# The gate work that rides on an LSTM's rounds: weights by DMA, products over five steps, ratios on VectorE

### What does this kernel compute?

```python
x = x + _L0_cond_ref(x, cond_1024)
x = x + _L1_cond_ref(x, cond_1024, Wx, Wh, b)         # LSTM, 1024 steps in sequence
x = x + _L2_cond_ref(x, cond_1024, W_f, b_f, W_i, b_i, W_h, b_h)
x = x + _L3_cond_ref(x, cond_1024, Wx, Wh, b)         # LSTM again
...
# _L2_cond_ref
forget_gate = sigmoid(einsum('bsd,hd->bsh', input_seq, W_f) + b_f)
input_gate = sigmoid(einsum('bsd,hd->bsh', input_seq, W_i) + b_i)
gate_sum = forget_gate + input_gate + EPS
forget_norm = forget_gate / gate_sum
input_norm = input_gate / gate_sum
candidate = einsum('bsd,hd->bsh', input_seq, W_h) + b_h
new_info = input_norm * candidate
# then cumulative sums over the sequence from log(forget_norm) and new_info
```

### What does the change do?

The chunk's weights come by three DMA transfers, one for each gate, issued when the round before has had its last gate read; they replace GpSimd's copy. The 12 products, before four each at steps 2, 3 and 4 of a round (counted from 0), are now 3, 3, 2, 2 and 2 at steps 0 to 4. ScalarE reads two gates after step 4 and the third after step 5. The sum, the reciprocal and the three products of the ratios are all on VectorE, in four pieces: sum and 32 columns of reciprocal before step 5, 48 before step 6, 48 before step 7, and the three products at the round's end.

```diff
@@ -42,7 +42,8 @@
 LATE = T * B // AB - 1
 RPB = AB // UB
 EARLY = LATE - 2
-GATES_AT = ((0, 2), (0, 3), (1, 0))
+Z_AFTER = (0, 3, 6, 8, 10, 12)
+TURNS = ((0, 32), (32, 80), (80, AB))
 
 
 RUNS = ((0, 3, 1), (0, 0, 3), (NF, 3, 1), (NF, 0, 3))
@@ -273,7 +274,7 @@
                                "gates_a tr_a pre_a g_a pr_a c_a tc_a hi_a h_a "
                                "gates_b tr_b to_b pre_b preo_b g_b pr_b c_b tc_b hi_b h_b xadd "
                                + " ".join(f"wh{k}" for k in range(wh_there, NC))
-                               + (" z chunk fic fi1 gsum rec inorm ninfo stored tw cw next" if front else ""))
+                               + (" z chunk0 chunk1 chunk2 fic gsum rec ci ninfo stored tw cw next" if front else ""))
         sbt = lambda n, shape, dt=F32: ctx.enter_context(nc.sbuf_tensor(tag + n, shape, dt))
         pst = lambda n: ctx.enter_context(nc.psum_tensor(tag + n, [P, 512], F32))
         M = NF * B
@@ -324,7 +325,6 @@
         if front:
             Z = pst("Z")
             FIC, GS, NORM = sbt("FIC", [P, 3, AB]), sbt("GS", [P, AB]), sbt("NORM", [P, 2, AB])
-            EPS = sbt("EPS", [P, AB])
             turned = first.banks[1:] + second.banks[1:] + [first.pre, second.pre, tanhs_c, Z]
         assert first.o[1] == second.gif[0]
         first.pre_o, pre_o_and_gif, o_and_gif = second.pre[:, 0:M], second.pre[:, 0:4 * M], (first.o[0], second.gif[1])
@@ -376,8 +376,16 @@
                     sp.dma_start(BR[part:part + 1, j, :], BP[j:j + 1, part, :]).then_inc(s["biasp"], 16)
             sp.wait_ge(s["biasp"], 16 * 3 * NJ)
             if front:
+                sp.wait_ge(s["cw"], 3 * NC)
+                sp.wait_ge(s["lo"], NC)
+                sp.wait_ge(s["cond"], NC + 1)
+                for w in range(3):
+                    sp.dma_start(front.chunk(w), front.wt_chunk(w, 0)).then_inc(s[f"chunk{w}"], 16)
                 for n in range(AHEAD, ROUNDS):
-
+                    if n + 1 < ROUNDS:
+                        sp.wait_ge(s["fic"], 2 * (n - AHEAD) + 2)
+                        for w in range(3):
+                            sp.dma_start(front.chunk(w), front.wt_chunk(w, (n + 1) % RPB)).then_inc(s[f"chunk{w}"], 16)
                     sp.wait_ge(s["ninfo"], n - AHEAD + 1)
                     sp.dma_start(front.stored(n % RPB, n // RPB - 1), NORM[:]).then_inc(s["stored"], 16)
                     if n == ROUNDS - 2:
@@ -385,6 +393,8 @@
                         for c in range(1):
                             sp.dma_start(front.ratios(c, 0, EARLY), front.stored_ratios(c, 0, EARLY)).then_inc(s["next"], 16)
                 sp.wait_ge(s["stored"], 16 * (1 + ROUNDS - AHEAD))
+                for w in range(3):
+                    sp.wait_ge(s[f"chunk{w}"], 16 * (ROUNDS - AHEAD))
                 sp.wait_ge(s["next"], 16 * (len(front.loads) + 1))
 
         @block.gpsimd
@@ -401,7 +411,7 @@
             nc.gpsimd.memset(BR[:], 0.0).then_inc(s["br0"], 1)
             nc.gpsimd.memset(ONES[:], 0.0).then_inc(s["ones"], 1)
             if front:
-                nc.gpsimd.memset(EPS[:], 1e-8).then_inc(s["stored"], 16)
+                nc.gpsimd.memset(NORM[:], 0.0).then_inc(s["stored"], 16)
             nc.gpsimd.memset(HH[:], 0.0).then_inc(s["xadd"], 2)
             pool.wait_ge(s["ones"], 1)
             nc.gpsimd.memset(ONES[0:3, :].rearrange("p (u s b) -> p u s b", s=2, b=B)[:, :, 0, :], 1.0).then_inc(s["ones"], 1)
@@ -418,12 +428,8 @@
                 if n:
                     pool.wait_ge(s["xh"], n)
                 parts_of_x(xt[:, :, n * VB:(n + 1) * VB], n, n + 1)
-            if front:
-                pool.wait_ge(s["cw"], 3 * NC)
 
             def a_round(r, c=None, block=None):
-                if c is not None:
-                    nc.gpsimd.tensor_copy(front.chunk, front.wt_chunk(c)).then_inc(s["chunk"], 1)
                 for v in range(2):
                     done = pool.snap(r * 2 + (v + 1))
                     pool.wait_ge(s["xw"], done)
@@ -434,18 +440,6 @@
                     pool.wait_ge(s["h_b"], ready)
                     here = xt[:, :, bass.ds(r * UB + v * VB, VB)].rearrange("p c (u b) -> p c u b", b=B)
                     nc.gpsimd.tensor_tensor(here, here, HH[:, v].rearrange("p u (c b) -> p c u b", b=B), ALU.add).then_inc(s["xadd"], 1)
-                    if c is not None and v == 0:
-                        front_n = pool.snap(r - (AHEAD - 1))
-                        pool.wait_ge(s["fic"], front_n)
-                        nc.gpsimd.tensor_tensor(GS[:], FIC[:, 0], FIC[:, 1], ALU.add).then_inc(s["fi1"], 1)
-                        pool.wait_ge(s["fi1"], front_n)
-                        nc.gpsimd.tensor_tensor(GS[:], GS[:], EPS[:], ALU.add).then_inc(s["gsum"], 1)
-                        pool.wait_ge(s["rec"], front_n)
-                        nc.gpsimd.tensor_tensor(FIC[:, 1], FIC[:, 1], GS[:], ALU.mult).then_inc(s["inorm"], 1)
-                        pool.wait_ge(s["stored"], pool.snap(r * 16 - 16 * (AHEAD - 1)))
-                        nc.gpsimd.tensor_tensor(NORM[:, 0], FIC[:, 0], GS[:], ALU.mult)
-                        pool.wait_ge(s["inorm"], front_n)
-                        nc.gpsimd.tensor_tensor(NORM[:, 1], FIC[:, 2], FIC[:, 1], ALU.mult).then_inc(s["ninfo"], 1)
 
             all_rounds(pool, a_round)
 
@@ -538,15 +532,17 @@
                             last = x_product(half, 1 - v, k, part)
                         if u == V - 1:
                             last.then_inc(s["xw"], 1)
-                        if c is not None and (v, u) in GATES_AT:
-                            w = GATES_AT.index((v, u))
-                            if w == 0:
+                        step = v * V + u
+                        if c is not None and step + 1 < len(Z_AFTER):
+                            if step == 0:
                                 pe.wait_ge(s["xadd"], pe.snap(r * 2 + 2))
-                                pe.wait_ge(s["chunk"], pe.snap(r - (AHEAD - 1)))
-                            for k in range(NC):
-                                last = nc.tensor.matmul(Z[:, w * AB:(w + 1) * AB], front.chunk[:, w * NC + k, :],
+                            for n in range(Z_AFTER[step], Z_AFTER[step + 1]):
+                                w, k = divmod(n, NC)
+                                if k == 0:
+                                    pe.wait_ge(s[f"chunk{w}"], pe.snap(r * 16 - 16 * (AHEAD - 1)))
+                                last = nc.tensor.matmul(Z[:, w * AB:(w + 1) * AB], front.chunk(w)[:, k, :],
                                                         xt[:, k, bass.ds(block * AB - AB, AB)], start=(k == 0), stop=(k == NC - 1))
-                            if w == 2:
+                            if step + 2 == len(Z_AFTER):
                                 last.then_inc(s["z"], 1)
 
             all_rounds(pe, a_round)
@@ -586,6 +582,10 @@
 
             def steps(scale, half_scale):
                 nc.scalar.activation(one_sig[:], m.eps[:], ACT.Sigmoid)
+
+                def gate(w, f, c):
+                    return nc.scalar.activation(FIC[:, w], Z[:, w * AB:(w + 1) * AB], f, bias=m.bias2[:, w, bass.ds(c, 1)])
+
                 def a_round(r, c=None, block=None):
                     for u in range(U):
                         now = act.snap(r * U + (u + 1))
@@ -604,9 +604,10 @@
                         nc.scalar.activation(second.tanh_c, second.c, ACT.Tanh, scale=0.5).then_inc(s["tc_b"], 1)
                         if c is not None and u == V:
                             act.wait_ge(s["z"], act.snap(r - (AHEAD - 1)))
-                            for w, f in enumerate((ACT.Sigmoid, ACT.Sigmoid, ACT.Identity)):
-                                last = nc.scalar.activation(FIC[:, w], Z[:, w * AB:(w + 1) * AB], f, bias=m.bias2[:, w, bass.ds(c, 1)])
-                            last.then_inc(s["fic"], 1)
+                            gate(0, ACT.Sigmoid, c)
+                            gate(1, ACT.Sigmoid, c).then_inc(s["fic"], 1)
+                        if c is not None and u == V + 1:
+                            gate(2, ACT.Identity, c).then_inc(s["fic"], 1)
 
                 all_rounds(act, a_round)
 
@@ -726,19 +727,32 @@
                 return nc.vector.scalar_tensor_tensor(nxt[:, :, B:2 * B], by_unit(HH[:, v, u, half.cols]), H_SCALE, nxt[:, :, 0:B],
                                                       ALU.mult, ALU.subtract)
 
+            def ratios(r, place):
+                front_n = dve.snap(r - (AHEAD - 1))
+                if place == 0:
+                    dve.wait_ge(s["fic"], dve.snap(r * 2 + (1 - 2 * AHEAD)))
+                    nc.vector.scalar_tensor_tensor(GS[:], FIC[:, 0], 1e-8, FIC[:, 1], ALU.add, ALU.add).then_inc(s["gsum"], 1)
+                    dve.wait_ge(s["gsum"], front_n)
+                if place < len(TURNS):
+                    lo, hi = TURNS[place]
+                    nc.vector.reciprocal(GS[:, lo:hi], GS[:, lo:hi]).then_inc(s["rec"], 1)
+                    return
```

(27 more changed lines are left out.)

### Where does the old version spend its time?

One profiled execution on the slowest core, in us unless ns is written; L12 is line 12 of the kernel. 1 busy time (PEld: TensorE's weight loads), 2 busy tenths in 40 slices (PEclk: granted clock), 3 DMA queues, 4 the chain that ended last, 5 costly groups with the idle time before them and its releaser, 6 DMA issues. The chain is left out here.

```text
span 7874.4 us, 410188 instructions
## 1 busy us (share of the span) xinstructions
PE 5453.9 (69%) x171584; PEld 4399.5 (56%) x171584; DVE 5701.7 (72%) x35464; ACT 2262.2 (29%) x12975; POOL 1286.5 (16%) x2888
## 2 busy tenths in 40 slices
PE   1677777777777777777731777777776676667666
PEld 1466666666666666666630555555555555555555
DVE  7677777777777777777778766766676666677776
ACT  4322222222222222222233222222222222222222
POOL 5112212212212212212223000000000000000000
PEclk5899999999999999999975999999999999999999
DMA  3000000000000000000011000000000000000001
GB/s 98 5 4 5 5 4 5 5 4 5 5 4 5 5 4 5 5 4 5 5 74 54 0 0 0 0 0 0 0 0 0 0 0 0 0 0 0 0 0 43
DMA packets 67286, 69.76 MB, mean 9 GB/s; under 512 B 8240, under 2 KB 56496, under 8 KB 66224
## 3 DMA queue, kind: packets, MB, share of 16 engines
q1 hardware_dynamic: 67248, 69.28, 2.6%
HBM read 44.60 MB, written 24.64 MB: 9 GB/s over the span
## 5 line engine op out<-in xcount | busy, mean ns | idle before, releaser
L470 PE MATMUL q_PA<-scratch,q_H 128*8 128x256 f16 (+1 forms) x32768 | 1257.7, 274 | 1059.9 <-DVE q_H L726 1059.9
L470 PE MATMUL p_PA<-scratch,p_H 128*8 128x256 f16 (+1 forms) x32768 | 1265.8, 275 | 873.7 <-DVE p_H L726 871.2
L470 PEld LDWEIGHTS q_PA<-scratch,q_H 128*8 128x8 f16 (+1 forms) x32768 | 646.9, 90 | 1488.4 <-DVE q_H L726 1347.7
L470 PEld LDWEIGHTS p_PA<-scratch,p_H 128*8 128x8 f16 (+1 forms) x32768 | 662.0, 90 | 1249.9 <-DVE p_H L726 1101.4
L470 PE MATMUL p_PB<-scratch,p_H 128*8 128x256 f16 (+1 forms) x32768 | 1262.1, 275 | 0.0
L470 PE MATMUL q_PB<-scratch,q_H 128*8 128x256 f16 (+1 forms) x32768 | 1249.5, 273 | 0.0
L700 DVE STREAM_TRANSPOSE q_GT<-q_PA 128x192 f32<-128x192 f32 (+1 forms) x2048 | 526.3, 295 | 743.1 <-PE q_PA L470 743.1
L700 DVE STREAM_TRANSPOSE p_GT<-p_PA 128x192 f32<-128x192 f32 (+1 forms) x2048 | 526.4, 296 | 663.7 <-PE p_PA L470 663.7
L470 PEld LDWEIGHTS p_PB<-scratch,p_H 128*8 128x8 f16 (+1 forms) x32768 | 839.0, 92 | 65.6
L470 PEld LDWEIGHTS q_PB<-scratch,q_H 128*8 128x8 f16 (+1 forms) x32768 | 834.1, 92 | 60.3
L593 ACT ACTIVATE p_GBA<-p_PREA 128x24 f32<-128x24 f32 x1024 | 195.7, 191 | 1924.5 <-DVE p_PREA L705 1924.5
(11 more groups left out here) (245 smaller groups left out, 9780.5 us busy)
## 6 DMA issues: line engine op xcount, KB each, us to landing
kept<-p_NORM SPq DMA_DIRECT2D x124, 128.0 KB, 1.8
scratch<-in_x_dram SPq DMA_DIRECT2D x8, 1024.0 KB, 5.4
out_dram<-xa SPq DMA_DIRECT2D x16, 512.0 KB, 6.1
scratch<-kept SPq DMA_DIRECT2D x4, 1984.0 KB, 8.1
xb<-kept SPq DMA_DIRECT2D x3, 1984.0 KB, 21.5
xb<-in_L_cond_Wx_dram SPq DMA_DIRECT2D x8, 384.0 KB, 6.7
xb<-in_L_cond_Wh_dram SPq DMA_DIRECT2D x8, 384.0 KB, 6.9
xa<-in_L_cond_Wx_dram SPq DMA_DIRECT2D x8, 384.0 KB, 5.9
```

The source lines that it names most:

```text
L470: last = nc.tensor.matmul(half.banks[buf][Q * j:Q * j + rows, 0:GA * Q], H[:, u, k, 0:rows], w16[:, part, k, j, half_cols(half)], start=False,
```

### How fast was the old version?

| | before |
|---|---|
| median of 3 runs | 7875.28 us (7873.35 to 7877.06) |
| span of the profiled execution | 7874.4 us |
| PE busy | 5453.9 us, 69% |
| DVE busy | 5701.7 us, 72% |
| ACT busy | 2262.2 us, 29% |
| POOL busy | 1286.5 us, 16% |

### What did the forecast say?

The recurrence's chain through TensorE, VectorE and ScalarE was taken as the bound. Gate work of 1.9 us a round less 0.4 us coming back, times 124, saves 186 us: 7,690 us, range 7,645 to 7,745 us.

### Did it help?

New time over old: 0.9752, so faster.

| | before | after |
|---|---|---|
| median | 7875.55 us (7873.35 to 7877.06) | 7680.18 us (7678.06 to 7681.56) |
| ratio after/before | | 0.9752, 95% interval 0.9739 to 0.9766 |
| span of the profiled execution | 7874.4 us | 7676.2 us |
| POOL busy | 1286.5 us, 16% | 839.1 us, 11% |

What follows compares the result with a forecast made beforehand.

Steps and rivals of the forecast that it cites:

- The gate work costs 1.9 us a round: First LSTM's rounds of eight steps: 29.55 us against about 27.6 us in the second LSTM, which has no gate work.
- the floor: Whole kernel: removing all gate-work cost, 238 us over 124 rounds, would leave 7,637 us; no more can be won.
- The copy holds VectorE off: First LSTM: GpSimd's 1.46 us copy stretches a VectorE addition to 1.11 us; the chain loses about 1.1 us, removed by DMA.
- The other 0.8 us: Rest of the gate work's cost per round: GpSimd ratio operations stretching VectorE's additions, and four fp32 products; both should go.
- 0.4 us come back on VectorE: Cost per round of the work newly put on VectorE, 0.4 us, subtracted from the 1.9 us to be won.
- 0.1 at the first reciprocal: The 32-column reciprocal, behind the sum and its wait for the second gate, ends some 0.1 us after the next transposes could start.
- 0.3 at the loop's edge: VectorE's three 128-column products nearly fill their gap and meet GpSimd's addition to x there: 0.3 us.
- The reload is hidden: DMA weight load from step 6, first used 8.7 us later: first 256 KB under 5 us, all three parts 14 us.
- The slowdown that I feared: DMA reload of 768 KB takes 28 us, third part some 9 us late each round: about 8,790 us; chance of slower 0.03.
- The sum: Whole kernel: 1.9 less 0.4 is 1.5 us a round, times 124 is 186 us; 7,875 less 186 is about 7,690 us.

### Why was the prediction right?

The measured cause of the 195 us is that GpSimd's work no longer holds VectorE off inside the recurrence. Three parts lead from the kernel before to the kernel after, one added to the other: with the copy replaced by the DMA the kernel took 7,762 us instead of 7,876 us, 114 us less; with the products spread over five steps as well 7,746 us, 16 us less; with the ratio arithmetic moved from GpSimd to VectorE as well 7,680 us, 66 us less. Together that is 196 us. Seen from the other end, the kernel after with its products put back into three steps took 18 us more. A round is 29.50 us before and 27.89 us after on the mean.

- *The gate work costs 1.9 us a round against the second LSTM, so 7,637 us is the floor.* Nearly right: 29.50 less 27.65 is 1.85 us over all rounds, 229 us in 124 of them and not 238 us (1.9 times 124 is itself 236). That was partly luck. The 29.55 us came from a fourth round, one at the turn of the outer loop; without a fall of TensorE's clock the mean is 29.36 us, and only the 16 rounds with such a fall bring it to 29.50 us. And the floor was one for this round only. With GpSimd's x work moved into VectorE's gaps as well, in both LSTMs, the kernel took 7,624 us, since the second LSTM's own rounds lost 0.1 us in the same way.
- *The copy holds VectorE off and costs 1.1 us.* The mechanism was right, and the term too large: with only the copy replaced by the DMA the mean round fell by 0.91 us. Of this 0.14 us were something I had not seen, TensorE at half its clock behind the copy: four useless matmuls in the kernel before, which keep the clock up, bring the mean round from 29.50 to 29.36 us. The copy's own part is 0.77 us. I had read it from a fourth round, where the step falls from 4.59 to 3.70 us without the copy, 0.89 us; in the three others it falls from 4.33 to 3.63 us, 0.70 us.
- *The other 0.8 us are GpSimd's ratio operations and four products behind the bias products.* Right: the ratio operations cost 0.16 us in step 5 (of steps 0 to 7 of a round) and 0.55 us in step 7, the products 0.16 us in step 4, and each came back when it alone was put back. A further 0.1 us, which the prediction put at nothing, lies in step 0: without the copy it takes 3.65 us, against 3.55 us in the second LSTM. Most of it went when GpSimd's preparation of the next x was moved away from VectorE's first addition.
- *0.4 us come back on VectorE, 0.1 at the first reciprocal and 0.3 at the loop's edge.* It was 0.24 us, all at the edge, where one round follows another: 0.17 us in three rounds of four, 0.47 us in the fourth, where the transposes start 0.31 us later still. The first reciprocal overruns its gap by 0.08 us, and its step keeps 3.44 us.
- *The reload is hidden: the first 256 KB take under 5 us, all three parts 14 us, and the first is used 8.7 us later.* Right, and the times were far too long: a transfer takes 2.9 us from issue to landing, all three have landed after 4.4 us, and the first product that reads them comes after 8.8 us. The slowdown that I feared, with 28 us for the three, was not near. With the ratio work moved off the edge, the seven other steps keep 3.44 to 3.45 us under the same traffic.

The sum was 1.9 less 0.4, 1.5 us a round or 186 us; found were 1.85 less 0.24, 1.61 us a round, and 195 us in the medians. The copy's wrong size did not enter it, since the whole cost came from the difference between the two LSTMs' rounds, which holds everything, the clock too. What was mis-sized in the sum is the 0.4 us that come back, with 0.24 us measured. That the 0.14 us of the clock went too was luck: I had not known of them, and counted the whole difference as removable.

What the prediction did not ask is whether the parts stand alone. The ratio arithmetic on VectorE without the DMA made the kernel 52 us slower (7,928 us): the third product at the round's end lasted 1.57 us beside the copy, where it takes 0.28 us alone, and the clock fell in many rounds, for which four useless matmuls a round gave 109 us back (7,819 us). The DMA was worth 114 us with the ratios on GpSimd, and 229 us (7,928 to 7,698 us) with them on VectorE, the products in three steps both times.

### What carries over to other kernels?

In a latency-bound loop, place GpSimd's work by VectorE's gaps: count which VectorE operations with two SBUF inputs it meets and for how long each is held. Cutting a 1.46 us copy into six made each hold shorter and the kernel slower. Moving one engine's work to another can lose until the thing it now meets has moved too, so test the parts together as well as alone. Read the cost of a part over all rounds and not from one, since rounds at an outer loop's turn differ.

### What did the runs show of the hardware that I had not expected?

- TensorE's granted clock fell to 0.50, 1.2 GHz, for between 3 and 4 us after idle times of 2.0 to 2.3 us: in 16 of 124 rounds of the kernel before, and in 86 with the ratios on VectorE and the copy on GpSimd. Why it fell in one round and not in the next, with the same idle time, no run shows. Four fp32 matmuls of 128 columns in the idle time kept it at 1.00 and made that second kernel 109 us faster, and the kernel before 17 us.
- One GpSimd copy of 1536 columns took 1.46 us, six of 256 columns 2.11 us.
- At the turn of the outer loop VectorE's transposes started 0.31 us later than in other rounds when its gap was full, and 0.11 us later when it was empty.
- While 768 KB a round were reloaded from SBUF to SBUF by DMA, the seven steps behind a round's first kept 3.44 to 3.45 us.
